# Cross-attention and feed-forward layer on one core: loads at the half switch issued from the sync queue, stores and combines spread over later steps, and the last three softmax scalings on VectorE

**Profile.** The page is one execution under the profiler, slowest core; times in us unless marked ns, Lnnn a source line. Parts: engine busy times, 40 slices in busy tenths (PEclk is TensorE's granted clock), DMA queues, the critical chain, the costliest instruction groups (busy, mean ns, idle before and its releaser), DMA issues.

```text
span 2302.3 us, 33274 instructions
## 1 busy us (share of the span) xinstructions
PE 2239.5 (97%) x10562; PEld 1867.5 (81%) x10562; DVE 1353.1 (59%) x2535; ACT 1041.1 (45%) x2264; POOL 1386.0 (60%) x981
## 2 busy tenths in 40 slices
PE   8999999999999998999999999889999999999999
PEld 6878887888888887888888888667887887878887
DVE  4772574777777777777777776323875324443432
ACT  3122133766666666666766666422333222321000
POOL 1320553788888887888888888555663353355110
PEclk9999999999999999999999999999999999999999
DMA  7765674677878779777787878477554454452111
GB/s 258 255 228 201 238 253 170 209 237 239 252 254 246 238 248 282 233 250 247 246 248 243 253 237 253 154 276 245 195 192 152 154 183 152 159 174 91 46 46 46
DMA packets 300779, 476.71 MB, mean 207 GB/s; under 512 B 23552, under 2 KB 195872, under 8 KB 300704
## 3 DMA queue, kind: packets, MB, share of 16 engines
q1 hardware_dynamic: 284448, 435.93, 58.6%
q10 hardware_dynamic: 15488, 37.75, 4.3%
q0 software_dynamic: 768, 2.10, 0.3%
HBM read 303.70 MB, written 171.98 MB: 207 GB/s over the span
## 4 chain that ended last, share of the span: by engine, by line
PE 76%; DVE 7%; DMA 5%; POOL 5%; issue 2%; SPq 2%; ACT 2%; ACTq 0%; POOLq 0%; DVEq 0%
PE ps L236 18%; PE ps L238 17%; PE ps L237 17%; PE ps L760 8%; PE ps L762 8%; PE ps L761 8%; DMA sq_scratch<-scores 4%; DVE rows L1387 1%; POOL s_buf L1483 1%; SPq L434 1%; DMA wraw<-in_L_xattn_Wo 1%; POOL rope_tmp L1483 1%; ACT wq_t L828 1%; POOL q_t L1543 1%; PE ps L784 1%
## 5 line engine op out<-in xcount | busy, mean ns | idle before, releaser
L236 PE MATMUL ps<-act_t,wq_t 128*128 128x512 f32 x1280 | 501.5, 392 | 7.5 <-DVE act_t L1171 4.4
L237 PE MATMUL ps<-act_t,wq_t 128*128 128x512 f32 x1280 | 500.4, 391 | 0.0
L238 PE MATMUL ps<-act_t,wq_t 128*128 128x512 f32 x1280 | 499.0, 390 | 0.0
L760 PE MATMUL ps<-b_parts,a_parts 128*128 128x512 f32 x896 | 353.8, 395 | 19.2 <-POOL b_parts L1561 13.8
L1561 POOL TENSOR_TENSOR b_parts<-wraw,b_parts 128x512 fp32r<-128x512 f32 x112 | 195.7, 1748 | 278.5 <-ACT b_parts L984 278.5
L1278 DVE TENSOR_TENSOR a_parts<-xring,a_parts 128x1024 fp32r<-128x1024 f32 x112 | 147.2, 1314 | 355.5 <-ACT a_parts L979 355.5
L1543 POOL TENSOR_TENSOR q_t<-pt_raw,q_t 128x1024 fp32r<-128x1024 f32 x124 | 299.0, 2411 | 89.8 <-ACT q_t L962 87.9
L761 PE MATMUL ps<-b_parts,a_parts 128*128 128x512 f32 x896 | 350.3, 391 | 0.0
L762 PE MATMUL ps<-b_parts,a_parts 128*128 128x512 f32 x896 | 350.2, 391 | 0.0
L979 ACT ACTIVATE a_parts<-xring 128x1024 fp32r<-128x1024 f32 x112 | 118.7, 1060 | 426.7 <-PE ps L762 400.9
L236 PEld LDWEIGHTS ps<-act_t,wq_t 128*128 128x128 f32 x1280 | 241.3, 189 | 56.4 <-DVE act_t L1171 5.2
(11 more groups left out here) (129 smaller groups left out, 4342.1 us busy)
## 6 DMA issues: line engine op xcount, KB each, us to landing
sq_scratch<-scores SPq DMA_DIRECT2D x124, 512.0 KB, 4.7
pt_raw<-sq_scratch SPq DMA_DIRECT2D x496, 128.0 KB, 3.1
xring<-left_scratch SPq DMA_DIRECT2D x112, 512.0 KB, 3.9
left_scratch<-s_buf SPq DMA_DIRECT2D x64, 640.0 KB, 4.7
wraw<-in_L_xattn_Wq SPq DMA_DIRECT2D x64, 512.0 KB
wraw<-in_L_xattn_Wo SPq DMA_DIRECT2D x64, 512.0 KB, 4.8
v_scratch<-kv_t ACTq DMA_DIRECT2D x32, 512.0 KB, 3.0
k_scratch<-kv_t ACTq DMA_DIRECT2D x32, 512.0 KB, 4.9
```

The costliest lines, as they stand in the source:

```text
L236: eng.matmul(dst, lh, rh, start=(k == first), stop=False)
L237: eng.matmul(dst, lh, rl, start=False, stop=False)
L238: mm = eng.matmul(dst, ll, rh, start=False, stop=(k == last))
L760: pe.matmul(dst, lh, rh, start=(begins and not onto), stop=False, skip_group_check=True)
```

**Timings so far.**

| | value |
|---|---|
| time, median of 3 (lowest to highest) | 2305.6 us (2300.57 to 2308.26) |
| profiled execution: its time, and its span | 2304.1 us, 2302.3 us |
| granted TensorE clock, mean | 0.994 |
| TensorE matmul busy | 2239.5 us, 97% |
| GpSimd, VectorE, ScalarE busy | 1386.0, 1353.1, 1041.1 us |
| ScalarE, scaling of the weights (L954, 128x256, four a unit) | 495 ns each |
| VectorE, low part of a left tile (L1278, 128x1024) | 1314 ns each |

**Reference program.**

```python
x = x + _L0_xattn_ref(_layernorm(x), ctx, ctx, pos, mask, Wq, Wk, Wv, Wo)
x = x + _L0_ffn_ref(_layernorm(x), qweight, qzeros, scales, bias)

def _L0_xattn_ref(query, key, value, position_ids, src_mask, Wq, Wk, Wv, Wo):
    q = query @ Wq            # 32 heads of 128; 8 batches x 256 queries, E = 1024
    k, v = key @ Wk, value @ Wv                    # 8 heads, each used by 4 query heads
    q, k = rotary(q, position_ids), rotary(k, position_ids)
    scores = einsum('bhqd,bhkd->bhqk', q, k) / sqrt(128)
    scores = where(src_mask == 0, -1e9, scores)
    attn = softmax(scores)
    return einsum('bhqk,bhkd->bhqd', attn, v).reshape(...) @ Wo

def _L0_ffn_ref(x, qweight, qzeros, scales, bias):
    W = scales * (unpack_4_bit(qweight) - unpack_4_bit(qzeros))   # 1024 x 1024
    return x @ W + bias
```

**Patch.** It does seven things. (1) The eight piece loads at the switch go from ScalarE's queue, where they were issued four at a time, to SyncE's, two at the end of each of units 2 to 5; ScalarE splits two pieces ahead of each of units 3 to 6, and VectorE sets the four new masks in units 6 and 7, two each. (2) The transpose of the layer norm's moments stands one value unit later. (3) In the output projection SyncE issues the step's loads ahead of the output stores; the stores of the sums go to steps 6 and 9, and GpSimd's combine is cut into two parts in steps 3, 4 and 6, 7. (4) The four loads for the feed-forward go to steps 20, 21, 22 and 23, and the unpacking starts three steps later. (5) The weights of the last three units are scaled by VectorE. (6) Those three units' transposes wait for VectorE. (7) ScalarE leaves the scaling out in the tail.

```diff
+            def load_next(i):
+                sp.wait_ge(xc_stored[i % 4], 32)
+                sp.wait_ge(q_done, 62 + 2 * (i // 4))
+                sp.dma_start(next_rows(i, 1).bitcast(F32), xc_dram[i]).then_inc(next_in[i], 16)
...
                     if switch:
+                        if 2 <= u8 <= 5:
+                            load_next(2 * u8 - 4)
+                            load_next(2 * u8 - 3)
...
             for s in range(4, STEPS):
+                load_step(s)
                 if s in (5, 7):
                     q = 62 + (s - 5) // 2
                     store_outputs(q, 31, q % 2)
+                if s in (6, 9):
+                    q = 62 + (s - 6) // 3
                     store_sums(q, 31, q % 2)
-                load_step(s)
...
                 if s == 20:
                     sp.dma_start(packed, qweight).then_inc(dense_in, 16)
+                if s == 21:
                     sp.dma_start(scale_rows, ...).then_inc(dense_in, 16)
+                if s == 22:
                     sp.dma_start(zero_words[:, :], ...).then_inc(dense_in, 16)
+                if s == 23:
                     sp.dma_start(bias_rows[:, :], ...).then_inc(bias_in, 16)
...
                 value_unit(V_H0_N1 + t, items=C_WV1 if t == 0 else None)
-                if t == 1:
+                if t == 2:
                     pe.wait_ge(ln_ready, 1)
...
             def turn(u8):
-                pe.wait_ge(p_ready, TAIL + (u8 - 3))
+                if u8 == 4:
+                    pe.wait_ge(p_ready, TAIL + 1)
+                else:
+                    pe.wait_ge(tail_scaled, u8 - 4)
...
-            def load_next(c):
-                for b in range(4):
-                    act.wait_ge(xc_stored[b], 32)
-                act.wait_ge(q_done, 62 + 2 * c)
-                for i in range(4 * c, 4 * c + 4):
-                    act.dma_start(next_rows(i, 1).bitcast(F32), xc_dram[i]).then_inc(next_in[i], 16)
...
                     if switch and 3 <= u8 <= 6:
+                        split_next(2 * u8 - 6)
                         split_next(2 * u8 - 5)
...
-                    if switch and u8 in (2, 4):
-                        load_next(u8 // 2 - 1)
...
-                    if not (last and u8 == UPG - 1):
+                    if not tail:
                         scaled(nG, nxt)
-                    if switch and 2 <= u8 <= 5:
-                        split_next(2 * u8 - 4)
...
-                if s >= 25 and s % 3 == 1 and s < 49:
-                    dense_hi((s - 25) // 3)
+                if s >= 28 and s % 3 == 1 and s < 52:
+                    dense_hi((s - 28) // 3)
...
+            def tail_scale(u8):
+                par = u8 % 2
+                dve.wait_ge(inv_ready, TAIL + (u8 - 3))
+                for j in range(2):
+                    for qt in range(2):
+                        op = dve.tensor_scalar(probs[:, par, j, qt, :], probs[:, par, j, qt, :],
+                                               inv_sum[:, par, j, qt:qt + 1], None, ALU.mult)
+                op.then_inc(tail_scaled, 1)
...
                     if not (last and u8 == UPG - 1):
                         inverse_sum(nG, nxt)
+                        if tail:
+                            tail_scale(nxt)
-                    if switch and u8 >= 3 and u8 < 7:
-                        set_mask(u8 - 3, 1)
+                    if switch and u8 >= 6:
+                        for b1 in range(2):
+                            set_mask(2 * (u8 - 6) + b1, 1)
...
-                if s in (3, 5):
-                    q = 62 + (s - 3) // 2
-                    for part in range(2):
-                        combine(q, q % 2, part)
+                if s in (3, 4, 6, 7):
+                    q = 62 + (s - 3) // 3
+                    combine(q, q % 2, s % 3)
```

More of the change, by code:

```diff
@@ L215, in build @@
         s_done, max_done, mask_set = sem("s_done"), sem("max_done"), sem("mask_set")
-        exp_done, inv_ready, p_ready = sem("exp_done"), sem("inv_ready"), sem("p_ready")
+        exp_done, inv_ready, p_ready, tail_scaled = sem("exp_done"), sem("inv_ready"), sem("p_ready"), sem("tail_scaled")
         squared, pt_in = sem("squared"), [sem(f"pt_in{i}") for i in range(2)]
@@ L1218, in _ @@
                 value_lo(V_H0_N1 + t)
-                if t == 2:
+                if t == 3:
                     dve.wait_ge(moments_turned, 1)
@@ L1424, in _ @@
                 step_lo(s)
-                if s == 23:
+                if s == 26:
                     dve.wait_ge(dense_in, 48)
@@ L1430, in _ @@
                                           ALU.bitwise_and).then_inc(z_step, 1)
-                if s == 24:
+                if s == 27:
                     dve.wait_ge(z_step, NIB)
-                if 24 <= s < 48:
+                if 27 <= s < 51:
                     if s % 3 == 0:
-                        dense_full((s - 24) // 3)
+                        dense_full((s - 27) // 3)
                     if s % 3 == 1:
-                        dense_lo((s - 25) // 3)
+                        dense_lo((s - 28) // 3)
                 if 82 <= s < 90:
```

**After the run.** New time over old: 0.9960, so close to no change.

| | before | after |
|---|---|---|
| time, median of 7 | 2305.1 us | 2296.5 us |
| lowest to highest | 2300.6 to 2308.3 us | 2290.6 to 2297.6 us |
| ratio, 95% interval | | 0.9960 (0.9947 to 0.9972) |
| span of the profiled execution | 2302.3 us | 2295.8 us |

The change takes 9 us off, where 21 us were forecast; 2296.5 us lies just above the range of 2276 to 2296 us. The direction was right and the size was not. The profiled execution after the change was the longest of its seven (2297.6 us), so the two spans differ by 6.5 us and not by 9.

What follows compares the result with a forecast made beforehand. The prediction took TensorE to bound the kernel, busy for all but 62.8 us, so only its waits could be won. 11.5 + 3.8 + 6.0 = 21.3 us took 2305.6 to 2284 us, range 2276 to 2296 us.

Steps and rivals of the forecast that it cites:

- the output projection: TensorE's 13.8 us of waits for the right tile's low part nearly all go, by earlier and spread loads; counted 11.5 us.
- the transpose of the layer norm's moments: TensorE's 3.8 us wait there for VectorE goes, as one value unit is longer than that; counted 3.8 us.
- the switch: Of TensorE's 7.3 us idle in three stretches 4.5 us goes, plus 1.5 us of clock; counted 6.0 us.
- the tail: TensorE waits 4.5 us for VectorE's low parts; earlier exponentials and later VectorE cancel; counted 0.
- the strongest way to a worse time: Pieces ahead of squares' stores, DMA full, second pair too late for unit 4: 2309 us, held unlikely; slower given 0.02.
- The clock: At the switch, one stretch granted 0.68 loses about 3.2 us of speed; 1.5 us of it counted as gain.

**Why the prediction was wrong in size and right in direction.**

The forecast was 2284 us: 11.5 us from the output projection, 3.8 us from the transpose of the layer norm's moments, 6.0 us from the switch (the exchange of the input halfway), 0 from the tail (the last four attention units). The measured time was 2296.5 us against 2305.1 us. The profiled executions differ by 6.5 us, and by stage: output projection -10.4, start (with the moments) -5.4, switch +8.0, tail +1.3 us. Of the 14.8 us between the forecast sum of 21.3 us and these 6.5 us, the switch accounts for 14.0.

**The main cause: the pieces of the input at the switch were issued too late, and what was forecast as a gain of 6.0 us became a loss of 7 to 10 us.** The change put each pair of the 512 KB loads at the end of SyncE's unit, behind the store of that unit's squares and the loads that wait for it. SyncE issues in program order and stood still for these waits: in the chain one store of squares took 8.86 us, the last pair went out only behind it, at 917.86 us, and TensorE waited 8.2 us for that pair's low parts and resumed at 927.04 us. In the same way the first pair held up TensorE for 6.0 us in unit 4. The Trainium skill, "DMA: Bandwidth & Descriptors", section "Anatomy of one DMA — SWDGE (gpsimd) path", says that a wait on a semaphore takes place on the issuing sequencer, ahead of dispatch. The trace agrees: the last pair needed the same count of finished query projections as the pair issued at 904.26 us, and still it left only after the 8.86 us.

Three runs and the stage lengths show it. With the switch put back the kernel took 2287.3 us (0.9928 of before). With the switch alone changed it took 2312.7 us (1.0042, interval 1.0028 to 1.0056). With the same pairs on the same queue but issued ahead of the squares' store it took 2288.0 us (0.9934): the last pair left 9 us earlier and the longest wait for a piece fell from 8.2 to 2.9 us. By stages, the stretch from the first score to the last query projection was 1048.4 to 1051.3 us in the four kernels with the late pairs, and 1041.8 to 1044.9 us in the four without.

**The step of the prediction that failed** is its count for the switch. It said that "the pieces' 4 MB remain, but in bursts of 1 MB, and ScalarE no longer issues them", and took 4.5 us of idle time and 1.5 us of clock from this. In place of the 4.5 us gained, TensorE's idle time from the first score to the last query projection rose by 7.1 us (13.9 to 21.0 us). The count looked at how large the bursts were and not at when they were issued. The trace of the kernel before had the answer. At the places that the four pairs were given, SyncE had just issued the four loads that wait for a unit's squares; those issues ended at 894.2, 899.8, 910.0 and 923.7 us, behind a store of squares that took 10.42 us in the chain. The pieces themselves left ScalarE's queue from 879 to 882 us (four) and from 904 to 908 us (four). So, estimated from that execution, the pairs at those places would leave some 5 to 19 us later than their pieces did; after the change they left at 881.7, 891.6, 904.3 and 917.9 us. SyncE's first and last such issues (start, duration, line), the store (start, duration) and ScalarE's issues of the pieces (duration in ns, first to last start):

```profile
891.78 2.38 SPq L434 DMA_DIRECT2D pt_raw<-sq_scratch  x4
...
921.98 1.75 SPq L434 DMA_DIRECT2D pt_raw<-sq_scratch  x4
```

```profile
881.28 10.42 DMA sq_scratch<-scores
```

```profile
L874 ACTq DMA_DIRECT2D act_t<-xc_scratch x8: 542/637/1089, 879.2 to 906.6; - x8
```

The prediction did name a late pair as the strongest way to a worse time, and held it unlikely. It had the second pair too late for unit 4, with a full DMA and the pieces' place ahead of the squares' stores as the reason. In unit 4 it was the first pair that cost 6.0 us, where its landing held up ScalarE, then VectorE and the low part of the query weights behind it; the second pair's wait was 0.5 us. In unit 6 the last pair cost 8.2 us. And issued ahead of the squares' stores the pairs cost nothing: it was their place behind them that did.

**The gain itself was not there either.** With the pairs in time the stretch is 1043.4 us, and 1043.3 us before the change. Between 830 and 1020 us TensorE is idle for 10.2 us with them and for 9.8 us before the change: spreading the same 4 MB over four issues removed none of it. Before the change the DMA share was near 1 in two of the three stretches of 10 us in which TensorE was idle (1.04 and 0.99), and the bytes are the same; that this is what holds the rest is argued and not shown, as no run took bytes away.

**The clock gave nothing back.** The prediction counted 1.5 us. Before, one stretch of 10 us was granted 0.68; after, two were low, 0.66 and 0.62, each with or right behind a wait of 6 to 8 us, and from 850 to 950 us the mean fell from 0.97 to 0.91 (it is 0.97 again with the pairs issued early). But much of the low clock fell on the waits themselves, where it costs nothing: of the 8.0 us that the stage lost, 7.1 are idle time, and TensorE's busy time rose by 0.9 us (1029.4 to 1030.4). The other kernels with late pairs have 1027.7 to 1029.1 us of busy time there and those without 1029.4 to 1029.9, so no loss to the clock is shown beyond the waits.

**The output projection was right.** 11.5 us were forecast from its loads ahead of the stores and one feed-forward load a step, and the stage got shorter by 10.4 us here and by 13.3 us with the projection's part of the change alone (2290.8 us, 0.9949 of before). The waits for the right tile's low part fell from 13.8 to 2.7 and 1.2 us. Of the 13.8 us, 10.0 came in the first steps and 3.9 behind the feed-forward loads; of these 1.9 and 0.8 us are left after the change, and 1.2 and 0 with the projection's part of the change alone. Both kinds of load thus did what they were counted for; the share of GpSimd's combine, now in two parts, was not tested apart. A new wait of 2.5 us took part of it: the last unpacking of the 4-bit weights, started three steps later, now falls on the step in front of the third product's accumulations. VectorE's queue after the change, in order of time (start, duration, line, what):

```profile
1733.21 1.23 DVE L1294 TENSOR_TENSOR a_parts<-xring,a_parts 128x1024 fp32r<-128x1024 f32 x1 [4.21 <-ACT a_parts L989]
1734.36 1.78 DVE L1413 TENSOR_SCALAR dense<-dense 128x1024 int32<-128x1024 int32 x1
1736.17 1.23 DVE L1416 TENSOR_TENSOR dense<-dense 128x1024 f32<-128x1024 int32 x1
1737.43 1.22 DVE L1418 TENSOR_TENSOR dense<-dense 128x1024 f32<-128x1024 f32 x1
1738.58 6.66 DVE L1406 TENSOR_TENSOR rows<-ps,rows 128x512 f32<-128x512 f32 x11
```

The three unpacking instructions take 4.2 us between the left tile and the accumulations that free PSUM. With the unpacking back three steps, accumulations follow the left tile at once, the longest wait is 0.2 us, and the kernel took 2290.0 us (0.9949, against 0.9960 with intervals that overlap).

**The moments were right in kind**: with their transpose, and VectorE's copy of it, one unit later TensorE's wait of 3.8 us is gone, and the first score came 5.4 us earlier. The 1.6 us above it were not counted. The kernel's first wait, which the change doesn't touch, was 0.4 us shorter (9.2 and 8.8 us), and TensorE's busy time up to the first score fell by 0.7 us (378.4 to 377.7), with the granted clock 0.97 from 150 to 200 us before and 1.00 after.

**The tail was slightly off.** That the scaling of the softmax weights on VectorE would gain as much as it costs ("the earlier exponentials and the later VectorE cancel") came out as a loss of 1.0 us: from the last query projection to the first step 30.0, 30.0, 29.6 and 30.0 us with VectorE's scaling, against 28.7, 29.2, 29.2 and 28.6 us with ScalarE's. TensorE's waits for VectorE's low parts are 6.1 us after the change and 4.5 us with only this scaling put back. By the total time these two cannot be told apart (0.9960 and 0.9958).

**What to carry to other kernels.**

Where a load moves to another queue, read from the trace when that queue passes its new place, and what it waits for just in front of it; a load behind a wait leaves as late as the wait ends (here the last pair 9 us later than in front of it), and how many bytes go at once was the smaller question. When a part of a change moves work in a loop by a few steps, look for the fixed work it now lands on: here three steps put 4.2 us of unpacking in front of the accumulations. Measure a change of many parts by stages, with the first and last start of one group of matmuls in each: two parts had gained 15.8 us, and two had lost 9.3.

**What the runs showed of the hardware.**

VectorE's scaling of a 128x256 tile of softmax weights in SBUF took about 0.35 us, and up to 2.5 us when GpSimd was at work. The twelve of them after the change, by duration in ns (min/median/max), and the first and second group of four on VectorE, with GpSimd's instruction of the same moment:

```profile
L1288 DVE TENSOR_SCALAR probs<-probs,inv_sum x12: 341/346/2485, 1448.7 to 1463.0; 128x256 f32<-128x256 f32 x12
```

```profile
1448.68 3.28 DVE L1288 TENSOR_SCALAR probs<-probs,inv_sum 128x256 f32<-128x256 f32 x4
...
1456.27 1.14 DVE L1288 TENSOR_SCALAR probs<-probs,inv_sum 128x256 f32<-128x256 f32 x4
```

```profile
1449.46 2.35 POOL L1562 TENSOR_TENSOR q_t<-pt_raw,q_t 128x1024 fp32r<-128x1024 f32 x1 [1.04 <-ACT q_t L972]
```

GpSimd's instruction began within the first group and ended at 1451.81 us; the group ended at 1451.96 us, 2.14 us longer than the second one, during which GpSimd stood idle. With the unpacking three steps earlier the two groups took 3.29 and 1.14 us, the first again beside this GpSimd instruction. GpSimd's 2.35 us are its ordinary time (2.41 us in the mean of the kernel before). The Trainium skill, "SBUF — State Buffer", section "Who interferes with whom", says that the pair of ports that the two engines share is a lock held for a whole instruction and not a split of the bandwidth. The trace agrees: one VectorE instruction of the first group took 2.49 us in place of 0.35, the group ended 0.15 us after GpSimd's instruction, and GpSimd's was no slower than usual. ScalarE's same scaling took 489 to 511 ns in all its 512 instances before the change. That it is this wait, and not VectorE's place in the order, which made the tail 1.0 us longer, was not tested.
